# Moving ScalarE's copy of a generated weight group one place ahead in its order of work

## The diff under test

The copy of a generated group stands behind the third score's exponential of its row of four, where it stood behind the fourth's. In the order of TensorE that fourth score (number 4g + 7, counted over all steps, in step g) is the first one that TensorE computes behind the group's four matmuls.

```diff
                 for g in range(STEPS):
                     for item in plan[g + 1]:
                         if item[0] == "hyp":
-                            after_score[JH * (g + 1) + 3] = item[1]
+                            after_score[JH * (g + 1) + 2] = item[1]
                 for m in range(JH * STEPS):
                     exponential(m)
                     u = m // (JH * KT)
                     if u and m == JH * KT * u + 2:
                         sums_out(u - 1)
                     if m in after_score:
                         generated_out(after_score[m])
```

## The program it belongs to

```python
q = split(x @ W_q.T); k = split(x @ W_k.T); v = split(x @ W_v.T)          # 16 heads of 16
attn = softmax(scale * einsum('bnqd,bnkd->bnqk', q, k), axis=-1)
o = einsum('bnqk,bnkd->bnqd', attn, v)
...
dWd = ((h_lang @ Wdd.T + bdd) * DELTA_SCALE).reshape(B, BN, D)             # generated
dWu = ((h_lang @ Wdu.T + bdu) * DELTA_SCALE).reshape(B, D, BN)             # generated
down = relu(einsum('bld,bnd->bln', x, Wd + dWd) + bd)
up = einsum('bln,bdn->bld', down, Wu + dWu) + bu
```

## Where the time went without the edit

| what | value |
| --- | --- |
| time, median of three | 821.86 us |
| profiled execution, its own time | 821.95 us |
| its span | 820.1 us |
| mean granted TensorE clock | 0.954 |
| TensorE busy | 734.3 us (90%) |
| VectorE busy | 564.8 us (69%) |
| ScalarE busy | 502.4 us (61%) |
| GpSimd busy | 144.5 us (18%) |
| share of TensorE in the chain that ended last | 69% |

### Profiler output for the unedited kernel

One profiled execution on the slowest core, in us unless ns is written; L12 is line 12 of the kernel. 1 busy time (PEld: TensorE's weight loads), 2 busy tenths in 40 slices (PEclk: granted clock), 3 DMA queues, 4 the chain that ended last, 5 costly groups with the idle time before them and its releaser, 6 DMA issues.

```text
span 820.1 us, 11150 instructions
## 1 busy us (share of the span) xinstructions
PE 734.3 (90%) x3942; PEld 423.9 (52%) x3942; DVE 564.8 (69%) x654; ACT 502.4 (61%) x848; POOL 144.5 (18%) x124
## 2 busy tenths in 40 slices
PE   7888949998999999999999889899998799888984
PEld 5746413333333333333343348677776576666763
DVE  4367537887888788788996416555858657879673
ACT  4444637776777777777878754346446654566551
POOL 4157210111020110000005825420220011001010
PEclk9879969999999999999999979999999999999998
DMA  6526873282563737342022212210000000000001
GB/s 184 178 90 169 212 168 112 81 157 76 125 143 84 185 92 138 125 72 40 7 60 71 72 34 66 76 52 0 1 1 0 1 1 0 26 1 0 26 1 51
DMA packets 41958, 61.09 MB, mean 74 GB/s; under 512 B 23344, under 2 KB 25520, under 8 KB 38384
## 3 DMA queue, kind: packets, MB, share of 16 engines
q1 hardware_dynamic: 41904, 60.39, 28.9%
HBM read 43.20 MB, written 15.34 MB: 71 GB/s over the span
## 4 chain that ended last, share of the span: by engine, by line
PE 69%; DVE 11%; ACT 8%; issue 5%; DMA 3%; SPq 2%; POOL 1%; ACTq 0%; DVEq 0%; POOLq 0%
PE ps L1660 15%; PE ps L1676 14%; PE ps L343 9%; PE ps L345 8%; PE ps L344 8%; PE ps L1615 7%; DVE neg_max L1287 2%; ACT probs L1028 2%; PE ps L1638 2%; DVE std L1364 2%; SPq L597 2%; DMA q_st<-max_parts 1%; PE ps L1756 1%; ACT hyp_sb L1042 1%; PE ps L1815 1%
## 5 line engine op out<-in xcount | busy, mean ns | idle before, releaser
L1287 DVE TENSOR_REDUCE neg_max<-ps 128x1 f32<-128x1024 f32 x256 | 302.6, 1219 | 87.8 <-PE ps L1615 87.5
L1028 ACT ACTIVATE probs<-ps 128x512 f32<-128x512 f32 x512 | 267.2, 604 | 98.6 <-PE ps L1660 98.5
L1660 PE MATMUL ps<-q_st,k_st 50*128 50x512 f32 x384 | 147.0, 457 | 17.5 <-DMA q_st<-max_parts 10.9
L1676 PE MATMUL ps<-probs,v_aug 128*17 128x512 f32 x1024 | 138.6, 614 | 0.7 <-ACT probs L1028 0.7
L1660 PEld LDWEIGHTS ps<-q_st,k_st 50*128 50x128 f32 x384 | 65.6, 187 | 127.9 <-ACT probs L1028 104.6
L1615 PE MATMUL ps<-k_st,q_st 48*128 48x512 f32 x384 | 119.1, 450 | 11.9 <-ACT hyp_sb L1042 7.5
L1615 PEld LDWEIGHTS ps<-k_st,q_st 48*128 48x128 f32 x384 | 54.6, 191 | 27.7 <-ACT hyp_sb L1042 11.9
L343 PE MATMUL ps<-up_hi,n_hi 128*128 128x512 f32 x128 | 56.5, 441 | 4.1 <-DVE ht L1424 4.0
L343 PE MATMUL ps<-n_hi,ffn_hi 128*128 128x512 f32 x128 | 55.8, 436 | 0.8 <-issue 0.8
L1402 DVE TENSOR_TENSOR gf<-act_sb,ps 128x512 f32<-128x512 f32 x32 | 21.9, 684 | 46.0 <-ACT act_sb L1115 45.7
L345 PE MATMUL ps<-up_lo,n_hi 128*128 128x512 f32 x128 | 51.9, 406 | 0.0
(11 more groups left out here) (191 smaller groups left out, 1176.5 us busy)
## 6 DMA issues: line engine op xcount, KB each, us to landing
hyp_w<-in_hyp SPq DMA_DIRECT2D x16, 1024.0 KB, 5.9
d_qk<-qk_sb SPq DMA_DIRECT2D x24, 256.0 KB, 3.7
q_st<-d_qk SPq DMA_DIRECT2D x30, 128.0 KB, 4.4
k_st<-d_qk SPq DMA_DIRECT2D x30, 128.0 KB, 7.4
unit_raw<-in_ffn SPq DMA_DIRECT2D x8, 384.0 KB, 6.0
x_t<-in_x SPq DMA_DIRECT2D x4, 512.0 KB, 5.9
d_qk<-qk_more SPq DMA_DIRECT2D x8, 256.0 KB, 2.6
d_o<-av_sb SPq DMA_DIRECT2D x64, 32.0 KB
```

The source lines that it names most:

```text
L1028: nc.scalar.activation(probs[:, score_slot(m)], ps[:, ST_BANK + m % 3, :], ACT.Exp, scale=SCALE).then_inc(exp_done, 1)
L1287: nc.vector.tensor_reduce(neg_max[:, u % 2, col:col + 1], ps[:, bank:bank + 2, :].rearrange("p h x -> p (h x)"), axis=AX.X, op=ALU.max, ne ...
L1660: nc.tensor.matmul(ps[:, ST_BANK + m % 3, :], k_st[slot][to, key:key + P], q_st[slot][to, at:at + CH], start=True, stop=True).then_inc(st_ ...
L1676: last = nc.tensor.matmul(ps[32 * j:32 * j + HD + 1, AV_BANK, :], v_aug[:, quad // NQ * KT + kt, quad % NQ * JH + j, :], probs[:, score_sl ...
```

## Timing with the edit

The edit saved 1.1% of the run time.

The kernel after takes 812.06 us (median of 6 runs, 808.67 to 815.29), the kernel before 821.3 us in the same comparison (median of 6, 814.13 to 826.81): a ratio of 0.9888, with a 95% interval from 0.985 to 0.9927. The profiled execution after has a span of 810.9 us, 9.2 us under that of before. The order of instructions on TensorE and VectorE is the same in both kernels; only ScalarE's order differs.

What follows compares the result with a forecast made beforehand. In steps with a generated group, one loop through TensorE and ScalarE was taken as the bound. A gain of 0.6 to 0.65 us a group, times 16 about 10 us, led to 812 us, range 806 to 818 us.

Steps and rivals of the forecast that it cites:

- the cost of a group: Steps with a generated group: 3.35 us behind the first exponential against 2.65 us plain, 0.70 us coming from the copy.
- the move is paid for by idle time of ScalarE: ScalarE ahead of a group's first exponential: the copy moves into 1.44 us of waiting, and no work is removed.
- delays the first exponential by some 0.05 us: ScalarE behind the moved copy: the group's first exponential starts near 203.51, forecast as some 0.05 us late.
- the copy to start about 0.10 us behind the group's matmuls: ScalarE's moved copy: runs from about 203.05 to 203.63, the group's matmuls being over at 202.95.
- The rival that led to 829 us: Group's end seen later than modelled: each first exponential slips up to 0.46 us, making 829 us; slower by over 1%: 0.03.
- the second row would find its bank free when its turn comes: TensorE's second row of maxima: the copy ends about 203.63, where before the row could not start before 204.60.
- The sum: Whole kernel: 0.6 to 0.65 us gained a group, times 16 about 10 us, with 12.0 us as ceiling.

## Looking back

### Why the prediction was right

The kernel gained because the copied PSUM bank is released earlier. In a step with a generated group of weights its second row of maxima needs the bank that ScalarE's copy frees, and the last of the step's four scores (the fourth score below; the first exponential is that of the first of the four), the values and the next step's scores stand behind that row in TensorE's order and wait with it. The kernel before left TensorE idle on this for 12.0 us over 16 groups, up to 0.8 us each; after the change that wait is gone from the profile, and the median fell from 821.3 to 812.06 us. Holding that row back alone, until about where the old copy had ended and with ScalarE's order as after the change, put the time back to 822.29 us.

The prediction's points:

- It read the cost of a group as 0.70 us, the difference between 3.35 us behind a group's first exponential and 2.65 us in a plain step. That held: after the change the step behind the first exponential takes 2.65 us (198.37 to 201.02). Moving the copy one exponential further back added 0.50 us to such a step (3.85 us) and raised TensorE's idle time on the copy to 19.8 us.
- It said that the move is paid for by idle time of ScalarE and delays the first exponential by some 0.05 us (by its own figures 0.03, 203.51 less 203.48). From the first exponential of the step before to that of the group it is 3.55 us after the change (194.82 to 198.37) and was 3.51 us (199.97 to 203.48): 0.04 us.
- It took the copy to start about 0.10 us behind the group's matmuls; it starts 0.06 us behind (197.88 behind 197.82). The rival that led to 829 us, that the group's end is seen later than the profile has it, was a fair doubt: the Trainium skill's page "Perfetto Trace Analysis" (section "Tensor Engine Instruction (MATMUL, LD_WEIGHTS)") says that a matmul's end in the profile is worked out from its size and not observed. Here ScalarE's copy, which waits for that end, started 0.06 us behind the modelled one.
- It said that the second row would find its bank free when its turn comes. That is nearly so: the row still starts just behind the copy's end (198.52 behind 198.47), but without idle time of TensorE, and the fourth score would have waited until 199.02 anyway, for the first exponential.
- It left out the other explanation of the gain, that the three exponentials behind the copy were delayed by 0.46 us. That delay costs nothing measurable: with a second copy of 0.62 us, which nothing reads, put in the old place, the kernel took 809.85 us.
- The sum was 0.6 to 0.65 us a group, about 10 us. By the trace it is 0.66 us (0.70 less 0.04), times 16 about 10.6 us. From the exponential behind the first group to the last copy of attention's sums the kernel after takes 10.30 us less (123.63 to 450.59 us before, 123.98 to 440.64 after). Dips of the clock hide another 0.4 us of the gain: the stretch from 171.71 to 197.12 us of before is 2.4 us longer than a like one at the full clock, that from 259.63 to 285.63 us of after 2.8 us.
- The span fell by less, 9.2 us. The kernel after reached the first group 0.35 us later, and it lost 0.94 us at its very end. From ScalarE's last activation to the end of the span (length, busy time of PE, PEld, DVE, ACT, POOL, granted clock, DMA share, GB/s), before and after:

```profile
812.31:820.13 7.82, 2.03 (x6) 1.13 (x6) 2.94 (x4) 0.69 (x1) 0.00 (x0) 0.71 0.17 67
```

```profile
802.14:810.90 8.76, 2.93 (x6) 1.83 (x6) 2.95 (x4) 0.69 (x1) 0.00 (x0) 0.50 0.15 60
```

The work is the same, six matmuls, but the granted clock is 0.50 where it was 0.71. No run asks why it fell earlier there.

That the median came within 0.06 us of the forecast is luck. The forecast took 10 us off 821.86; the comparison took 9.24 us off 821.3, with executions that spread over 12.7 us before the change and 6.6 us after it. The interval of the gain, 0.7 to 1.5%, leaves open whether it is over 1%.

That a row which waits on TensorE holds up a score that doesn't is what the whole gain rests on. In the kernel before, the fourth score of a group's step started at 204.61 us, 0.01 us behind the row at 204.60, though the exponential that it needed was over at 204.08 (203.48 + 0.60):

```profile
204.61 0.49 PE L1660 MATMUL ps<-q_spare,k_spare 50*128 50x512 f32 x1
204.94 0.39 PE L1615 MATMUL ps<-k_spare,q_spare 48*128 48x512 f32 x1
```

The Trainium skill's page "TensorE: Matmul & The Clock Gate" (section "Step-by-step: what each phase is for") says that matmuls stay in program order and only weight loads are pulled ahead. The trace agrees in that the score did not pass the row while it waited. It does not agree to the letter: the row is two matmuls, both ahead of the score in the program, and the second starts at 204.94, 0.33 us behind the score.

### What to carry to other kernels

When an engine copies a result out of PSUM, ask first who needs the bank next and what stands behind that instruction in its engine's order; a good place for the copy is where its engine would otherwise wait for work that the producer issues later. The sign that such a move is open is a pair of rows: the producer idle on the copy (0.75 us here) and the copying engine idle just before the instruction that the copy stands behind (1.44 us here). To tell a held bank from a busy engine, test each alone: make the producer wait as long as before with the copy in its new place, and put a copy that holds no bank in the old place. Here the first took the whole gain away (822.29 us) and the second none of it (809.85 us).

### What the runs showed of the hardware

The clock made a small wait dear. With the copy one place further back than in the kernel before, TensorE's idle time ahead of the second row grew from 0.75 to 1.24 us a group, 8 us in all, but the kernel took 841.66 us against 820.52, 21 us more. Its mean granted clock was 0.931 to 0.937 in all four executions, and 0.952 to 0.968 in the thirteen of the kernel before beside them; only ScalarE's order differs between the two. In the pair of groups copied at 350.38 and 360.50 us TensorE stood idle for 1.24 us just before 351.02, and from 352 us on the granted clock was near 0.5, the lower level of 1.2 GHz, where the kernel before kept 1.00 through the same work. The idle time alone doesn't settle it: the pair at 276.60 us, with the same idle times, kept 1.00, and so did the stretch behind it up to 302.18 us; the pair at 202.40 us kept 1.00 too, but the stretch behind it, 209.76 to 229.15 us, stands at 0.91. That the longer idle times are what lowered the clock is likely, since nothing else changed in TensorE's work, but it is not shown apart from the move. Fine stretches of this run show the fall (length, busy time of PE, PEld, DVE, ACT, POOL, granted clock, DMA share, GB/s):

```profile
349.00:352.00 3.00, 1.76 (x12) 0.72 (x14) 1.43 (x2) 2.18 (x5) 0.00 (x0) 1.00 0.18 44
352.00:355.00 3.00, 3.00 (x16) 1.44 (x8) 1.68 (x2) 1.55 (x4) 0.00 (x0) 0.54 0.37 73
355.00:358.00 3.00, 3.00 (x18) 0.53 (x16) 1.69 (x2) 1.07 (x3) 0.00 (x0) 0.50 0.70 287
```

TensorE reads as fully busy at 352 to 358 us, yet at half the clock; busy time alone would not have shown the loss. The Trainium skill's page "TensorE: Matmul & The Clock Gate" (section "A second HAM failure mode: psum-queue depth-cycling") tells of a kernel that cycled through PSUM banks, whose TensorE stood idle briefly and often between groups of matmuls, and whose clock swung between half and full rate. The swing between the two levels is seen here too (1.00, 0.54, 0.50 above); that it has the same cause is not shown.
